# Small early reads of weight blocks on ScalarE's DMA queue, in a gated cross-attention block on eight cores

## The chip, the cores and the metric

The kernel runs on the 8 cores of one Trainium2 chip, one batch element a core, each with its own copies of the inputs in device memory. The time is device microseconds of the slowest core. The engines of a core are TensorE (PE in the profile, with its weight loads as PEld), VectorE (DVE), ScalarE (ACT), GpSimd (POOL) and SyncE (SP), which here issues all transfers; 16 DMA engines move the data.

## What is computed

Cut to what matters, for one batch element of 128 tokens and width 512:

```python
xn = layernorm(x)                      # 128 x 512
h  = rmsnorm(xn) * ln_weight
q, k, v = h @ w_q.T, ctx @ w_k.T, ctx @ w_v.T          # 32 heads of 128 each: 128 x 4096
score = softmax(mask(q_h @ k_h.T + position_bias_h))   # per head, 128 x 128
attn  = concat_h(score_h @ v_h)                        # 128 x 4096
x = x + tanh(g_xattn) * (xn + attn @ w_out.T)
y = layernorm(x)
out = x + tanh(g_ffn) * (y @ W_base.T + b_base + top-2-of-8 LoRA experts of y)
```

Everything is float32. The four weights `w_q`, `w_k`, `w_v` and `w_out` are 8 MB each and the position bias is 2 MB: some 38 MB are read once each by every core.

## The kernel before

The heads are taken in 8 groups of four. A group needs one block of 1 MB of each of the four weights (called K, Q, V and O with the group's number here: K0, Q0, V0, ..., O7) and 256 KB of bias. The list `BLOCKS` sets the order in which blocks are loaded: K0, Q0, V0, then for each group g from 1 to 7 Kg, Qg, Vg and O of the group before, and O7 last. In device memory block g of a weight is `tensor[g]`, 128 rows (one a partition) of 2048 numbers, so that rows lie 8 KB apart and blocks of one weight follow each other 1 MB apart.

SP issues every load in program order (`load`, line 206; `load_bias`, line 212; `x`, the context, and the small arrays from line 214 on). K0, Q0 and V0 come in four pieces of 256 KB, later blocks in two of 512 KB. Blocks go into a ring of 8 buffers; a block's load waits (lines 195 to 205) until the block that had the buffer has been used. ACT issues no DMA before the change.

PE works through the groups in a fixed order: K projection, transposes of the last group's probabilities, Q projection, attention product of the last group, half of V, the score products (line 547), the other half of V, and the output product of the last group. V and O blocks are multiplied in three passes with an upper and a lower part: ACT rounds the piece to the upper part (line 299, `upper`), DVE subtracts (line 377), and PE's products of V and O (line 514) wait for that. K and Q blocks go to PE as they land. The second half of V0 takes the split way too; its first half goes to PE as it is (line 529).

ACT's order in the loop over groups is: copy of the K projection, copy of the transposed probabilities (`copy_probabilities`), the two upper parts of V (`upper_block`), copy of the Q projection (its end lets PE start the score products), copy of the attention product, the upper parts of O, four exponentials, copy of V. At the start ACT waits for the context; DVE and GpSimd make the two normalisations of x, and PE starts with transposes of their result.

Of the kernel before, what the change touches and what calls it, by code (L numbers as in the profile page):

```python
# [14 lines left out]
P = 128  # L15
# [4 lines left out]
G = H // GH  # L20
# [17 lines left out]
LAST = G - 1  # L38
# [25 lines left out]
def flamingo_block(nc, x, ctx_t, mask, small, bias, w_k, w_q, w_v, w_o, w_base, w_lora, w_up, b_base, out):  # L64
    weights = {KEY: w_k, QUERY: w_q, VALUE: w_v, OUTPUT: w_o}
    stack = ExitStack()
    with stack:
        def sb(name, shape, dt=F32):
            return stack.enter_context(nc.sbuf_tensor(name, shape, dt))

        def sem(name):
            return stack.enter_context(nc.semaphore(name))
# [47 lines left out]
        hw = sb("hw", [P, ER])  # L120
        hwt = sb("hwt", [P, P])
        y_sb = sb("y_sb", [P, D])

        ps_k, ps_q, ps_v, ps_s, ps_pt, ps_at, ps_o, ps_free = [
            stack.enter_context(nc.psum_tensor(f"bank{n}", [P, W], F32)) for n in range(8)]
# [29 lines left out]
        lora_ps, route, ratio_ok, hw_ok, hwt_ps, hwt_ok, y_ps, y_ok = [  # L155
            sem(n) for n in ("lora_ps", "route", "ratio_ok", "hw_ok", "hwt_ps", "hwt_ok", "y_ps", "y_ok")]
        bg_ok, x1b_ok, stored = sem("bg_ok"), sem("x1b_ok"), sem("stored")

        lnw, gate = small_sb[:, 0:DC], small_sb[:, DC:DC + 2]
        HWT_AT = 2  # L160
        ROUTE_GAP = 2

        def cols(k):
# [25 lines left out]
        @block.sync  # L189
        def _(sp):  # L190
            def load(n, piece):
                kind, g = BLOCKS[n]
                own = chunks(n, piece)
                before = n - RAW_RING
                if before >= 0 and piece == 0:
                    if before == AT[VALUE, 0]:

                        sp.wait_ge(block_used, before + 1)
                    elif before in SPLIT:

                        sp.wait_ge(lower_ok, split_count(before, PIECES[before] - 1))
                    else:

                        sp.wait_ge(block_used, before + 1)
                src = weights[kind][g, :, W * own.start:W * own.stop].rearrange("p (c n) -> p c n", n=W)
                sp.dma_start(raw_of(n, piece), src).then_inc(raw_in[n % RAW_RING][piece], 16)  # L206

            def load_bias(g):
                if g >= 2:

                    sp.wait_ge(bm_ok, g - 1)
                sp.dma_start(bias_sb[:, g % 2, :, :], bias[g, :, :, :]).then_inc(bias_in[g % 2], 16)  # L212

            sp.dma_start(x_sb[:, :], x).then_inc(x_in, 16)
            sp.dma_start(ctx_raw[:, :, :], ctx_t).then_inc(ctx_in, 16)
            load(0, 0)
            sp.dma_start(small_sb[:, :], small).then_inc(small_in, 16)
            for piece in range(1, PIECES[0]):
                load(0, piece)
            sp.dma_start(mask8[:, :], mask).then_inc(mask_in, 16)  # L220
            for n in range(1, len(BLOCKS)):
                for piece in range(PIECES[n]):
                    load(n, piece)
                kind, g = BLOCKS[n]
                if n == AT[QUERY, 0]:
                    load_bias(0)
                if kind == KEY:
                    load_bias(g)
            sp.dma_start(lora_w[:, :, :].rearrange("p c n -> p (c n)"), w_lora).then_inc(lora_in, 16)
            sp.dma_start(base_w[:, :, :].rearrange("p c n -> p (c n)"), w_base).then_inc(base_in, 16)  # L230
            sp.dma_start(bb[:, :], b_base).then_inc(bb_in, 16)
            sp.dma_start(up_w[:, :], w_up).then_inc(up_in, 16)
            for n, own in enumerate(HALVES):
                sp.wait_ge(y_ok, n + 1)
                sp.dma_start(out[:, own], y_sb[:, own]).then_inc(stored, 16)
            sp.wait_ge(stored, 16 * len(HALVES))

        @block.gpsimd
        def _(pool):
# [51 lines left out]
        @block.scalar  # L291
        def _(act):
            def upper(n, piece):
                wait_loaded(act, n, piece)
                at = SPLIT.index(n)
                if at >= SPLIT_RING and piece == 0:

                    act.wait_ge(block_used, SPLIT[at - SPLIT_RING] + 1)
                act.activation(part_of(n, piece, 0), raw_of(n, piece), ACT.Copy).then_inc(upper_ok, 1)  # L299

            def upper_block(n):
                for piece in range(PIECES[n]):
                    if (n, piece) not in UNSPLIT:
                        upper(n, piece)

            def copy(dst, src, ready, count, done):
                act.wait_ge(ready, count)
                act.activation(dst, src, ACT.Copy).then_inc(done, 1)  # L308

            def copy_projection(dst, src, kind, g, done):  # L310
                copy(dst[:, :], src[:, :], block_used, AT[kind, g] + 1, done)

            def softmax_exp(g, n):
                act.wait_ge(nmax_ok, g + n + 1)
                for k in range(*parts(g)[n]):
                    last = act.activation(p_sb[:, cols(k)], p_sb[:, cols(k)], ACT.Exp, bias=nmax[:, k:k + 1],  # L316
                                          accum_out=sums[:, k:k + 1])
                last.then_inc(exp_ok, 1)

            def copy_probabilities(g, n):  # L320
                own = span(parts(g)[n])
                copy(pt_sb[:, own], ps_pt_of[n][:, own], pt_ps, g + n + 1, pt_ok)

            def attention_upper(g, n):
                own = span(parts(g)[n])
                copy(at_hl[:, 0, own], ps_at_of[n][:, own], at_ps, g + n + 1, at_hi_ok)

            act.wait_ge(ctx_in, 16)
            act.activation(ctx_hl[:, 0, :, :], ctx_raw[:, :, :], ACT.Copy).then_inc(ctx_hi_ok, 1)
            act.wait_ge(small_in, 16)  # L330
            act.activation(tg[:, :], gate, ACT.Tanh).then_inc(tanh_ok, 1)
            act.wait_ge(xt_ps, 1)
            for c in range(*PAIRS[0]):
                act.activation(xt[:, c, :], ps_xt[0][:, cols(c)], ACT.Copy, scale=lnw[:, c:c + 1]).then_inc(xt_ok[0], 1)
            act.wait_ge(gated_ok, 1)
            act.activation(acc[:, :], x_sb[:, :], ACT.Identity, bias=gated[:, 1:2], scale=gated[:, 0:1]).then_inc(acc_ok, 1)
            copy_projection(kt_sb, ps_k, KEY, 0, kt_ok)
            upper_block(AT[VALUE, 0])
            copy_projection(qt_sb, ps_q, QUERY, 0, qt_ok)
            softmax_exp(0, 0)  # L340
            copy_projection(v_sb, ps_v, VALUE, 0, v_ok)
            for g in range(1, G):
                copy_projection(kt_sb, ps_k, KEY, g, kt_ok)
                copy_probabilities(g - 1, 0)
                upper_block(AT[VALUE, g])
                if g == LAST:
                    upper(AT[OUTPUT, g - 1], 0)
                copy_projection(qt_sb, ps_q, QUERY, g, qt_ok)
                attention_upper(g - 1, 0)
                if g < LAST:  # L350
                    upper_block(AT[OUTPUT, g - 1])
                    softmax_exp(g, 0)
                else:
                    upper(AT[OUTPUT, g - 1], 1)
                    softmax_exp(g, 0)
                    softmax_exp(g, 1)
                copy_projection(v_sb, ps_v, VALUE, g, v_ok)
            upper(AT[OUTPUT, LAST], 0)
            copy_probabilities(LAST, 0)
            attention_upper(LAST, 0)  # L360
            copy_probabilities(LAST, 1)
            upper(AT[OUTPUT, LAST], 1)
            attention_upper(LAST, 1)

            copy(x1t[:, 0:DC // 2, :].rearrange("p c n -> p (c n)"), ps_x1t[0][:, HALVES[0]], x1t_ps, 1, x1t_ok[0])
            act.wait_ge(x1c_ok, 2)
            act.activation(y_sb[:, :], x1c[:, :], ACT.Square, accum_out=square[:, :]).then_inc(square_ok, 1)
            act.wait_ge(rstd1_ok, 1)
            act.wait_ge(route, ROUTE_GAP)
            act.activation(ratio[:, :], gap[:, :], ACT.Exp, scale=rstd1[:, 0:1]).then_inc(ratio_ok, 1)  # L370
            copy(hwt[:, :], ps_hwt[:, 0:P], hwt_ps, 1, hwt_ok)

        @block.vector
        def _(ve):
# [97 lines left out]
            link(ve.tensor_tensor(gap[:, :], top[:, 1:2], top[:, 0:1], ALU.subtract), wait=False)  # L472
            assert steps[0] == ROUTE_GAP
            link(ve.max_index(top_i[:, :], top[:, :], logits))
# [18 lines left out]
        def _(pe):  # L493
# [139 lines left out]
            for n, own in enumerate(HALVES):  # L633
                for c in range(DC):
                    if n == 1 and c == HWT_AT:
                        pe.wait_ge(hw_ok, 1)
# [65 lines left out]
```

## Time and profile before

| | |
|---|---|
| median of 3 runs | 151.68 us (151.54 to 153.1) |
| the profiled execution | 152.82 us |
| span of its slowest core (core 4) | 151.0 us |
| spans of the cores | 146.0 to 151.0 us |
| busy on core 4: PE, DVE, ACT, POOL | 136.8, 69.8, 71.0, 17.1 us |
| read by a core | 38.05 MB, 254 GB/s over the span |

The span runs from the first to the last instruction of a core; the time of an execution is that of the slowest core, and holds 1.82 us more than its span. The chain of waits is followed back from the last instruction: at each step to what released it. A group's stretch of PE work takes 14.9 us where nothing is waited for, so that eight of them make up most of the span.

### The profile page before, as it was taken

How to read it: one execution, taken by the hardware profiler on the slowest of the kernel's cores; microseconds unless marked ns; L12 is line 12 of the kernel's file. 1: busy time of each engine (PE TensorE's matmuls, PEld its weight loads, DVE VectorE, ACT ScalarE, POOL GpSimd, SP SyncE). 2: the span in 40 equal slices, each digit the busy share in tenths (PEclk: the TensorE clock that was granted, in tenths of full speed). 3: DMA queues.
4: the chain of work that ended last, by engine and by line, in shares of the span. 5: the costliest groups of instructions: out<-in, count | busy, mean ns of one | idle time of the engine just before them, and what ended most of it. 6: DMA issues, size and time to landing. Idle time of an engine off the chain costs nothing.

```text
span 151.0 us, 2712 instructions; the slowest of 8 cores (146.0 to 151.0 us)
## 1 busy us (share of the span) xinstructions
PE 136.8 (91%) x933; PEld 123.8 (82%) x933; DVE 69.8 (46%) x102; ACT 71.0 (47%) x149; POOL 17.1 (11%) x36
## 2 busy tenths in 40 slices
PE   6379948999999979999999999999999996999872
PEld 6379908998899859998999799989998996777751
DVE  0240015228623492368235923682367229964452
ACT  0530131657255625692467256924782378860210
POOL 2320301100020003002000030020000300030230
DMA  3999999999999999999999999999999985100002
GB/s 112 192 144 245 249 364 267 312 374 263 226 347 231 343 371 360 299 284 281 353 283 367 361 337 309 297 364 302 316 342 290 346 312 212 61 4 2 0 0 69
DMA packets 12685, 38.48 MB, mean 255 GB/s; under 512 B 1664, under 2 KB 1920, under 8 KB 12544
## 3 DMA queue, kind: packets, MB, share of 16 engines
q1 hardware_dynamic: 12672, 38.31, 82.0%
q8 instruction: 7, 0.11, 0.3%
q14 instruction: 6, 0.05, 0.1%
HBM read 38.05 MB, written 0.26 MB: 254 GB/s over the span
## 4 chain that ended last, share of the span: by engine, by line
PE 57%; SPq 17%; DMA 15%; DVE 4%; issue 3%; ACT 1%; DVEq 0%; ACTq 0%
PE bank L508 24%; PE bank L514 20%; DMA raw<-in_w_o 15%; SPq L206 14%; PE bank L558 4%; PE bank L547 3%; PE bank L539 2%; SPq L212 1%; PE bank L577 1%; DVE split L377 1%; DVE top_f L475 1%; ACT split L299 1%; PE bank L630 1%; PE bank L580 1%; DVE y_sb L490 1%
## 5 line engine op out<-in xcount | busy, mean ns | idle before, releaser
L377 DVE TENSOR_TENSOR split<-raw,split 128x1024 fp32r<-128x1024 f32 (+1 forms) x32 | 37.7, 1191 | 45.5 <-ACT split L299 45.3
L299 ACT ACTIVATE split<-raw 128x1024 fp32r<-128x1024 f32 (+1 forms) x32 | 32.5, 1030 | 15.7 <-DMA raw<-in_w_v 12.7
L508 PEld LDWEIGHTS bank<-ctx_raw,raw 128*128 128x128 f32 x256 | 31.9, 203 | 0.6
L508 PE MATMUL bank<-ctx_raw,raw 128*128 128x128 f32 x256 | 31.9, 286 | 0.0
L508 PE MATMUL bank<-xt,raw 128*128 128x128 f32 x256 | 29.9, 275 | 0.0
L508 PEld LDWEIGHTS bank<-xt,raw 128*128 128x128 f32 x256 | 29.2, 192 | 0.0
L514 PE MATMUL bank<-split,ctx_hl 128*128 128x512 f32 x90 | 24.3, 407 | 0.3 <-DVE split L377 0.3
L316 ACT ACTIVATE p_sb<-p_sb,nmax 128x128 f32<-128x128 f32 x32 | 12.5, 391 | 21.1 <-DVE nmax L399 21.1
L514 PE MATMUL bank<-split,at_hl 128*128 128x512 f32 x84 | 21.1, 396 | 1.1 <-DVE split L377 1.0
L254 POOL TENSOR_TENSOR bm<-bias_sb,mneg 128x512 f32<-128x512 f32 x8 | 10.2, 1279 | 96.0 <-DMA bias_sb<-in_bias 96.0
L514 PEld LDWEIGHTS bank<-split,at_hl 128*128 128x128 f32 x84 | 15.4, 188 | 5.2 <-issue 2.0
L514 PEld LDWEIGHTS bank<-split,ctx_hl 128*128 128x128 f32 x90 | 15.9, 189 | 3.2 <-issue 0.4
L308 ACT ACTIVATE kt_sb<-bank 128x512 f32<-128x512 f32 x8 | 4.8, 597 | 18.8 <-PE bank L508 18.8
L547 PEld LDWEIGHTS bank<-kt_sb,qt_sb 128*128 128x128 f32 x64 | 8.2, 191 | 4.1 <-issue 3.6
L547 PE MATMUL bank<-kt_sb,qt_sb 128*128 128x128 f32 x64 | 8.6, 277 | 2.6 <-ACT qt_sb L308 2.6
L558 PE MATMUL bank<-pt_sb,v_sb 128*128 128x128 f32 x64 | 8.7, 277 | 0.3 <-ACT pt_sb L308 0.3
L558 PEld LDWEIGHTS bank<-pt_sb,v_sb 128*128 128x128 f32 x64 | 7.9, 192 | 0.7 <-issue 0.7
L406 DVE RECIPROCAL rinv<-sums 128x4 f32<-128x4 f32 (+1 forms) x9 | 1.6, 174 | 12.9 <-ACT p_sb L316 12.9
L388 DVE TENSOR_TENSOR at_hl<-bank,at_hl 128x512 fp32r<-128x512 f32 (+1 forms) x9 | 5.7, 628 | 2.3 <-ACT at_hl L308 2.1
L409 DVE SCALAR_TENSOR_TENSOR p_sb<-p_sb,allowed,rinv 128x512 f32<-128x512 f32 (+1 forms) x9 | 6.2, 691 | 0.9
L396 DVE TENSOR_TENSOR p_sb<-bank,bm 128x512 f32<-128x512 f32 (+1 forms) x9 | 5.6, 625 | 1.3 <-PE bank L547 1.3
L399 DVE TENSOR_REDUCE nmax<-p_sb 128x4 f32<-128x512 f32 (+1 forms) x9 | 5.6, 627 | 0.9
(82 smaller groups left out, 89.7 us busy)
## 6 DMA issues: line engine op xcount, KB each, us to landing
raw<-in_w_o SPq DMA_DIRECT2D x16, 512.0 KB, 20.3
raw<-in_w_k SPq DMA_DIRECT2D x14, 512.0 KB, 19.4
raw<-in_w_q SPq DMA_DIRECT2D x14, 512.0 KB, 21.0
raw<-in_w_v SPq DMA_DIRECT2D x14, 512.0 KB, 20.1
bias_sb<-in_bias SPq DMA_DIRECT2D x8, 256.0 KB, 18.8
raw<-in_w_k SPq DMA_DIRECT2D x4, 256.0 KB, 6.0
raw<-in_w_q SPq DMA_DIRECT2D x4, 256.0 KB, 9.8
raw<-in_w_v SPq DMA_DIRECT2D x4, 256.0 KB, 9.5
```

The source lines that it names most:

```text
L206: sp.dma_start(raw_of(n, piece), src).then_inc(raw_in[n % RAW_RING][piece], 16)
L254: pool.tensor_tensor(bm[:, g % 2, :, :], bias_sb[:, g % 2, :, :], spread, ALU.add).then_inc(bm_ok, 1)
L299: act.activation(part_of(n, piece, 0), raw_of(n, piece), ACT.Copy).then_inc(upper_ok, 1)
L316: last = act.activation(p_sb[:, cols(k)], p_sb[:, cols(k)], ACT.Exp, bias=nmax[:, k:k + 1], accum_out=sums[:, k:k + 1])
L377: ve.tensor_tensor(part_of(n, piece, 1), raw_of(n, piece), part_of(n, piece, 0).bitcast(F32), ALU.subtract).then_inc(lower_ok, 1)
L388: ve.tensor_tensor(at_hl[:, 1, own], ps_at_of[n][:, own], at_hl[:, 0, own].bitcast(F32), ALU.subtract).then_inc(at_lo_ok, 1)
L396: ve.tensor_tensor(p_sb[:, own], ps_s_of[n][:, own], bm[:, g % 2, heads, :].rearrange("p h k -> p (h k)"), ALU.add).then_inc(scored, 1)
L409: ve.scalar_tensor_tensor(own, own, allowed[:, 0:1], rinv[:, heads].unsqueeze(2).to_broadcast([P, part[1] - part[0], P]), ALU.mult, ALU.mu ...
L508: mm = pe.matmul(dst[:, cols(h)], raw[:, n % RAW_RING, c, cols(h)], tokens[:, c, :], start=c == 0 and h == 0, stop=c == DC - 1 and h == GH ...
L514: mm = pe.matmul(dst, left[a], right[b], start=first and n == 0, stop=last and n == 2, skip_group_check=True)
L547: last = pe.matmul(ps_s_of[n][:, cols(h)], qt_sb[:, cols(h)], kt_sb[:, cols(h)], start=True, stop=True)
L558: last = pe.matmul(ps_at_of[n][:, cols(h)], v_sb[:, cols(h)], pt_sb[:, cols(h)], start=True, stop=True)
```

## The change

ACT issues small DMAs that read two numbers of each of the 128 rows of a block into a scratch tile `touch`, which nothing else reads. At the start it issues five, ahead of its first wait: of K0, Q0, V0, bias 0 and O0. In groups 1, 3 and 5, after the copy of the probabilities and ahead of the upper parts of V, it issues four: of K, Q, V and O of the next group (2, 4 and 6). All 17 count into one semaphore, `touched`, on which SP alone waits, at its end. No other instruction, buffer or wait is changed.

```diff
+        touch = sb("touch", [P, 5, G, 2])
+        touched = sem("touched")
+        TOUCHES = 5 + 4 * ((G - 1) // 2)
...
             sp.wait_ge(stored, 16 * len(HALVES))
+            sp.wait_ge(touched, 16 * TOUCHES)
...
+            def early_read(n, tensor, g):
+                act.dma_start(touch[:, n, g, :], tensor[g, :, 0:2]).then_inc(touched, 16)
+            for n, tensor in enumerate((w_k, w_q, w_v, bias.rearrange("g p h k -> g p (h k)"), w_o)):
+                early_read(n, tensor, 0)
             act.wait_ge(ctx_in, 16)
...
             for g in range(1, G):
                 copy_projection(kt_sb, ps_k, KEY, g, kt_ok)
                 copy_probabilities(g - 1, 0)
+                if g % 2 == 1 and g < LAST:
+                    for n, tensor in enumerate((w_k, w_q, w_v)):
+                        early_read(n, tensor, g + 1)
+                    early_read(4, w_o, g + 1)
                 upper_block(AT[VALUE, g])
```

On ACT, at the program's start, the row before and then the rows of the change (a name in brackets is the semaphore waited for):

```order
L329 ACTIVATE ctx_hl<-ctx_raw 128x512 [waits ctx_in]
```

```order
L335 DMA touch<-in_w_k 128x2
L335 DMA touch<-in_w_q 128x2
L335 DMA touch<-in_w_v 128x2
L335 DMA touch<-in_bias 128x2
L335 DMA touch<-in_w_o 128x2
L340 ACTIVATE ctx_hl<-ctx_raw 128x512 [waits ctx_in]
```

The five DMAs stand ahead of ACT's first wait. On ACT in group 1 (`pt_sb` is the copy of the probabilities, `split` the upper part of V1, `qt_sb` the copy of the Q projection), before and then with the change:

```order
L308 ACTIVATE pt_sb<-bank 128x512 [waits pt_ps]
L299 ACTIVATE split<-raw 128x1024 [waits raw_in5_0]
L299 ACTIVATE split<-raw 128x1024 [waits raw_in5_1]
L308 ACTIVATE qt_sb<-bank 128x512 [waits block_used]
```

```order
L313 ACTIVATE pt_sb<-bank 128x512 [waits pt_ps]
L335 DMA touch<-in_w_k 128x2
L335 DMA touch<-in_w_q 128x2
L335 DMA touch<-in_w_v 128x2
L335 DMA touch<-in_w_o 128x2
L304 ACTIVATE split<-raw 128x1024 [waits raw_in5_0]
L304 ACTIVATE split<-raw 128x1024 [waits raw_in5_1]
L313 ACTIVATE qt_sb<-bank 128x512 [waits block_used]
```

Four DMAs stand between the copy of the probabilities and the first upper part; groups 3 and 5 read alike, and no other engine's work has moved.

## Rows read from the trace of the kernel before

**Rows 1.** Page's first line, and the cores: span and clock of each.

```profile
span 151.0 us, 2712 instructions; the slowest of 8 cores (146.0 to 151.0 us)
...
core 1: 146.7 us, clock 0.999
core 2: 146.0 us, clock 1.000
...
core 4: 151.0 us, clock 1.000
```

**Rows 2.** Chain of waits, core 2: start us, us, what.

```profile
9.94 8.99 DMA raw<-in_w_v
```

**Rows 3.** Chain of waits, core 4.

```profile
28.22 23.30 DMA raw<-in_w_o
...
54.19 2.98 PE bank L514 x12
```

**Rows 4.** PE's timeline, core 2 then 4: start, us, instruction, [idle before <-releaser].

```profile
20.91 1.13 PE L547 MATMUL bank<-kt_sb,qt_sb 128*128 128x128 f32 x8 [0.57 <-ACT qt_sb L308]
...
20.50 1.10 PE L529 MATMUL bank<-raw,ctx_raw 128*128 128x512 f32 x2 [1.04 <-DMA raw<-in_w_v]
23.05 1.13 PE L547 MATMUL bank<-kt_sb,qt_sb 128*128 128x128 f32 x8 [1.45 <-ACT qt_sb L308]
```

**Rows 5.** Windows, core 1: stretch, us, busy PE/PEld/DVE/ACT/POOL, PEclk, DMA share, GB/s.

```profile
30.50:34.50 4.00, 4.00 (x32) 3.74 (x31) 3.06 (x3) 3.08 (x5) 0.00 (x0) 1.00 0.99 210
45.00:49.00 4.00, 4.00 (x33) 3.78 (x33) 2.63 (x3) 3.52 (x5) 0.00 (x0) 1.00 1.04 354
58.50:62.50 4.00, 4.00 (x38) 4.00 (x37) 2.29 (x2) 2.96 (x5) 0.00 (x0) 1.00 0.98 221
73.00:77.00 4.00, 4.00 (x38) 4.00 (x37) 1.89 (x2) 2.96 (x5) 0.00 (x0) 1.00 0.96 317
86.50:90.50 4.00, 4.00 (x38) 4.00 (x37) 0.49 (x1) 2.62 (x4) 0.00 (x0) 1.00 0.98 234
101.00:105.00 4.00, 4.00 (x39) 4.00 (x38) 0.15 (x2) 2.22 (x4) 0.00 (x0) 1.00 0.98 304
```

**Rows 6.** Windows, core 4, the start.

```profile
7.00:9.50 2.50, 1.16 (x6) 1.19 (x7) 0.56 (x1) 0.56 (x4) 1.32 (x5) 1.00 1.01 84
...
11.00:13.50 2.50, 2.50 (x14) 2.50 (x14) 0.29 (x1) 0.00 (x0) 0.30 (x1) 1.00 0.87 139
13.50:20.00 6.50, 5.96 (x47) 5.13 (x46) 0.00 (x0) 0.60 (x1) 1.27 (x1) 1.00 0.99 293
```

**Rows 7.** Timeline of SP's queue, core 4: start, us of issuing, transfer.

```profile
1.07 0.39 SPq L214 DMA_DIRECT2D x_sb<-in_x  x1
...
1.98 0.42 SPq L206 DMA_DIRECT2D raw<-in_w_k  x1
...
53.13 2.16 SPq L206 DMA_DIRECT2D raw<-in_w_q  x2
```

**Rows 8.** Timeline of core 4's start, DVE and ACT.

```profile
5.00 0.69 DVE L414 BATCH_NORM_STATS2 stats<-x_sb 128x6 f32<-128x512 f32 x1 [3.67 <-DMA x_sb<-in_x]
5.14 1.28 ACT L329 ACT_TABLE_LOAD   x1 [5.14 <-DMA ctx_raw<-in_ctx_t]
```

**Rows 9.** Timelines of ACT, DVE and PE, core 4, group 3.

```profile
61.33 0.59 ACT L308 ACTIVATE pt_sb<-bank 128x512 f32<-128x512 f32 x1
61.81 1.06 ACT L299 ACTIVATE split<-raw 128x1024 fp32r<-128x1024 f32 x1
...
62.97 1.23 DVE L377 TENSOR_TENSOR split<-raw,split 128x1024 fp32r<-128x1024 f32 x1 [3.44 <-ACT split L299]
...
65.40 1.64 PE L514 MATMUL bank<-split,ctx_hl 128*128 128x512 f32 x6
```

**Rows 10.** DMA issues, core 4: transfer, count, KB each, median us to landing.

```profile
raw<-in_w_k SPq DMA_DIRECT2D x14, 512.0 KB, 19.4
...
small_sb<-in_small SPq DMA_DIRECT2D x1, 3.0 KB, 4.3
```

## The prediction

> **What bounds the kernel now.** I read the cores first, then the chain of waits on a fast and on the slowest core, then PE's idle time at the start, and last the rate of the DMAs in short windows. Rows are of the profiled execution, whose time is 152.82 us for a span of 151.0 [rows 1], so 1.82 us lie outside the span; it stands 1.14 us above the median of 151.68.
>
> The cores do the same work, but core 2 takes 146.0 us and core 4 takes 151.0 [rows 1]. On core 2 the chain's last wait for data ends at 9.94 + 8.99 = 18.93 us, with V0 [rows 2]; its first score products then start at 20.91 [rows 4], and from there the end is 146.0 - 20.91 = 125.1 us away, all of it PE's own work and short copies. That is what the work takes when data never fail. On core 4 the first score products start at 23.05 [rows 4], 2.14 us later, because PE waited 1.04 us for V0 and 1.45 for a copy that stands behind V0's upper parts on ACT. From there it needs 151.0 - 23.05 = 127.95, that is 2.86 more than core 2: its chain waits for O1 until 28.22 + 23.30 = 51.52 us, and PE resumes at 54.19 [rows 3]. So the time is that of the cores whose stream of weights is late, first at V0 and then again.
>
> Why is it late? Core 4's stream moves 293 GB/s from 13.5 to 20 us, but only 84 from 7 to 9.5 and 139 from 11 to 13.5 [rows 6], with the DMA engines busy. Later the dips have a period. On core 1, windows of 4 us about the time at which the loads come to K2, K4 and K6 show 210, 221 and 234 GB/s, and about K3, K5 and K7 354, 317 and 304 [rows 5]. Blocks lie 1 MB apart, so the dips come with every second megabyte of a weight: as if the first access to each 2 MB cost something. (That is my reading of the rows; no row names a cause.) The change reads a little of each such stretch ahead of the loads: of block 0 of all five arrays at the start, of blocks 2, 4 and 6 of the four weights a group early.
>
> **The change, part by part.**
>
> *Issuing, at the start.* A DMA issue with nothing in its way takes SP 0.39 to 0.42 us [rows 7], with the step to the next (1.98 - 1.07) / 2 = 0.46. ACT's five take about 2.3 us from about 1.1, and it waits for the context until 5.14 anyway [rows 8]: nothing. If the context came at once, 1 us of this would show.
>
> *Issuing, in groups 1, 3 and 5.* Four take 1.85 us on ACT's sequencer, between the copy of the probabilities and V's first upper part. The copy runs beside it: the part starts 61.81 - 61.33 = 0.48 us behind the copy now [rows 9], so it moves by about 1.85 - 0.35 = 1.5, a little of the copy being its own dispatch. Its cover is DVE's lower part ending at 62.97 + 1.23 = 64.20 and PE using it at 65.40 [rows 9]: 1.20 us. So 0.3 us a group shows on a core that is never short of data, 0.9 in all; where V is late the issues hide in that wait. Behind V's parts on ACT stand the copies of Q and of the attention product, and O's parts; each has as much room or more, so they add nothing of their own.
>
> *The transfers themselves.* 17 times 128 pieces of 8 bytes, 2 KB in all each. The nearest row is the small array of 3 KB, which lands 4.3 us after its issue [rows 10], behind other loads. Their bytes are nothing beside 38 MB; what each costs the DMA engines depends on whether the access is a first one, next. Nobody waits for them: SP does at its end, over 50 us after the last.
>
> *The first accesses at the start.* No row shows one from a second queue. Bounds: on core 4 the two dips lost 2.5 x (1 - 84/293) = 1.78 us and 2.5 x (1 - 139/293) = 1.31 us [rows 6]. The early reads of K0, Q0 and V0 go out within 1 us of each other, K0's 0.9 us ahead of its load (1.98 against 1.07 [rows 7]). At best all dips go; at worst all stay. I take it that accesses in flight together wait together, so that one dip stays, moved 0.9 us forward, and the other goes: the stream gains 1.31 + 0.9 = 2.2 us. The price is that x and the context are then in flight in that dip. x ends DVE's wait now at 5.00 [rows 8]; it is late by something between 0 and the whole dip of 1.78, and I take half, 0.9. The first score products of a core that has its data can start at 20.91 - 0.57 = 20.34, since 0.57 was still a wait for V0's parts [rows 4]; with x late by 0.9 that is 21.25.
>
> *The first accesses of blocks 2, 4 and 6.* K's windows at 210, 221 and 234 GB/s average 222, the others 325 [rows 5], so each loses 4 x (1 - 222/325) = 1.27 us. An early read overtakes loads that wait 19.4 us from issue to landing [rows 10] only if ACT's queue is served beside SP's. Between 0 and all of it goes; I take half, 1.9 us over three groups, since the early read has a dip of its own.
>
> **Sum.** Every core then has its first score products at about 21.25 and ends, with data in time, at 21.25 + 125.1 = 146.35; the issues in groups add 0.9: 147.25. Core 4's remaining lateness was 2.86; it now asks for data 23.05 - 21.25 = 1.8 us sooner, and gets them 2.2 + 1.9 = 4.1 sooner: 2.86 + 1.8 - 4.1 = 0.56 is left, and falls mostly in groups where ACT's issues wait too. I count 0.15: **147.4 in span, 149.2 us with what lies outside.** That is a level built on the fast cores, so the profiled execution's extra 1.14 does not enter it. This case alone reaches from 147.3 (x not late, no cost in groups: 20.34 + 125.1 + 1.82) to 150.8 (x late by 1.78, 0.9 in groups, a further 1.0 for data late again).
>
> **The rivals.**
>
> *Nothing is gained.* Either the dips are not first accesses, or the engine that meets one is held for as long whoever asks, so that the dip is moved and not removed. For it: core 4's dips at the start lie 4 us apart [rows 6], in a time in which loads of several arrays stand in the queue, so that no one access can be pointed at. Against it: the period of two blocks, in rows that alternate six times without exception. The slow cores stay data-bound, ACT's issues hide in their waits: 151.7 to 152.6, 151.9 likeliest.
>
> The Trainium skill, page "HBM Reference", section "Latency", gives 0.2 us for an access on average and 2 us under high load; by that rule the slow stretches would be load and not first accesses, and the early reads would change nothing, which is this rival. The trace so far bears against it: the core moves 84 GB/s in the dip and 293 after it [rows 6], so the slow stretch is not the one with most of its own load.
>
> *x is held by the early reads* (slower). If one engine serves both queues and stops at the first access, all five wait in front of x's pieces. Both dips then fall on x: 1.78 + 1.31 = 3.1 us. Core 4 has 1.04 + 1.45 = 2.49 us of room there [rows 4], so this decides from 2.5 us on; 0.6 goes over, and with 0.9 in groups and no gain in the stream the median moves by 1.5 and more: 153.6 us.
>
> By the Trainium skill, page "DMA: Bandwidth & Descriptors", section "Queues, rings and completion order", the queues of SP and ACT have a ring each on the same 16 DMA engines, and an engine takes packets from its rings in turn. No run here shows it. By that rule the early reads do overtake SP's waiting loads, and do share an engine with x.
>
> *ACT's issues wait behind SP's* (slower). SP's issues take 2.16 / 2 = 1.08 us in full flow, not 0.42 [rows 7], as its queue is full. If an issue of ACT meets the same, four take 4.3 us: V's part is 4.3 - 0.48 = 3.84 late against 1.20 of room, 2.64 a group, 7.9 in all; PE is then so late that data never are: 146.35 + 7.9 + 1.82 = 156.1. It decides from about 0.70 us an issue, where 3 x (4 x 0.70 - 1.68) = 3.4 us use up the gain and the 0.9 already counted. For it: nothing shows that the two queues issue independently. Against it: SP's wait looks like that for room in its own queue, and ACT's is empty.
>
> **Chances.** The gain as forecast 0.53, nothing gained 0.24, x held 0.10, ACT's issues held 0.13. About 1%, 1.5 us, can be told from no change in this kernel: faster is below 150.2, slower above 153.2. Of the first case 0.47 lies below 150.2 and 0.06 within 1%; the second lies within; the third and fourth are slower but for 0.01. So faster 0.47, the same 0.31, slower 0.22. The range, 147.0 to 153.8, takes in the first three cases and leaves out the fourth and some ends.
>
> **What would show it.** Right: spans of all cores close together at 146 to 148; on every core first score products at 20.3 to 22; no dip in the windows of K2, K4 and K6, above 280 GB/s; no chain that waits for O1 at 51 us; ACT's issues of 0.4 to 0.5 us; V's first lower part in groups 1, 3 and 5 at most 0.5 us late for PE. Wrong: dips as before (nothing gained); DVE waiting for x until 7.5 us or later (x held); ACT's issues of 0.7 us and more with PE waiting for DVE's `split` in groups 1, 3 and 5 (issues held).

## The result, and the profile after

The changed kernel takes 159.05 us (median of 4, 158.38 to 171.61), the kernel before in the same session 152.39 (151.54 to 153.23). The ratio is 1.048, 95% interval [1.042, 1.055]: slower by some 7 us, where 149.2 was forecast. The profiled execution took 158.38 us.

Ratios leave out executions over 1.5% above the kernel's fastest, among them all in which two or more cores ran at a granted clock of 0.8 to 0.9; where hardly any is left no ratio is given, and only cores whose clock stayed near 1 are compared.

Three of the cores of after: span and mean granted clock.

```profile
core 0: 154.7 us, clock 0.999
...
core 4: 156.8 us, clock 0.967
...
core 6: 150.6 us, clock 1.000
```

Before, the shortest core took 146.0 and the longest 151.0 [rows 1]; now the shortest, core 6, takes 150.6. The chain of waits of core 4 (start us, us, what) says where; of its 223 pieces these tell it apart from before.

```profile
3.87 2.94 SPq L209
...
13.40 8.83 DMA raw<-in_w_v
...
24.24 1.13 PE bank L562 x8
...
30.88 0.34 ACTq L335
...
34.64 1.06 ACT split L304
35.80 1.24 DVE split L392
37.16 1.63 PE bank L529 x6
38.79 0.89 PE bank L562 x8
...
100.68 2.27 PE bank L529 x6
102.95 1.71 PE bank L562 x8
```

Before, the chain waited for O1 until 51.52 [rows 3]. Now, in group 1, it goes through ACT's queue at L335, the early reads: L304 and L392 are the halves of V's split, L529 PE's use of them. The same passage stands in the chain at 62.87 and at 94.43. ACT's timeline of group 1 on core 4 shows what is in it.

```profile
2.96 0.45 ACTq L335 DMA_DIRECT2D touch<-in_w_o  x1
...
30.88 0.34 ACTq L335 DMA_DIRECT2D touch<-in_w_k  x1
30.93 0.59 ACT L313 ACTIVATE pt_sb<-bank 128x512 f32<-128x512 f32 x1
31.25 1.39 ACTq L335 DMA_DIRECT2D touch<-in_w_q  x1
32.66 1.17 ACTq L335 DMA_DIRECT2D touch<-in_w_v  x1
33.86 0.68 ACTq L335 DMA_DIRECT2D touch<-in_w_o  x1
34.64 2.00 ACT L304 ACTIVATE split<-raw 128x1024 fp32r<-128x1024 f32 x2 [3.12 <-issue]
```

At the start an issue takes 0.45 us, as SP's do [rows 7]. In a group the first takes 0.34, but the four together 0.34 + 1.39 + 1.17 + 0.68 = 3.58 (3.1 and 3.5 in groups 3 and 5). So V's first part begins 34.64 - 30.93 = 3.71 us behind the copy of the probabilities, where it was 0.48 [rows 9]: 3.23 later, against 1.20 of room. That leaves 2.0 for PE to wait; its row among the waits (us in total, times, longest) agrees.

```profile
PE bank L529 <- DVE split L392: 5.4, 3, 1.9
```

On the eight cores this wait is 3.4 to 5.4 us, where the kernel before has 0 to 3.2. On core 4 a second loss follows the third of these waits. Windows of core 4 around 101 us (stretch, us, busy PE/PEld/DVE/ACT/POOL, PEclk, DMA share, GB/s):

```profile
98.80:100.60 1.80, 0.00 (x0) 0.00 (x0) 1.29 (x2) 1.80 (x4) 0.00 (x0) 1.00 0.91 292
...
101.40:102.20 0.80, 0.80 (x3) 0.65 (x3) 0.80 (x3) 0.80 (x2) 0.00 (x0) 0.53 0.89 341
...
103.80:104.60 0.80, 0.80 (x6) 0.80 (x5) 0.74 (x1) 0.00 (x0) 0.00 (x0) 0.50 0.95 369
```

PE did nothing from 98.80 to 100.60, worked again, and was then granted 0.50, 1.2 GHz instead of 2.4, until after 104.6. In the chain its two groups took 2.27 and 1.71 us there, against 1.63 and 0.89 in group 1: 1.5 us lost. Cores 1 and 7 show the same, after 2.03 and 2.56 us of waiting; cores 0 and 5 waited 2.38 and 2.29 there and kept their clock.

The ledger of core 4: first score products at 24.24, 125.1 from there when nothing is late (the prediction's figure of core 2 of before), 5.4 of PE's waits, 1.5 of clock: 156.2 of the 156.8.

And the stream? Behind the waits of PE the loads run later than before, so that a block's window moves with it. Counted by the bytes that the DMA engines had moved, core 1's K2, K4 and K6 went in from 31.4 to 35.9, 59.3 to 63.7 and 87.3 to 91.6 us before, and from 32.8 to 37.4, 62.5 to 65.3 and 90.7 to 94.3 now. Windows of core 1 about K2, O1, K4, Q4, K6 and Q6, in this order:

```profile
30.50:34.50 4.00, 3.07 (x26) 2.86 (x26) 1.78 (x2) 2.94 (x5) 0.00 (x0) 1.00 1.03 250
...
45.00:49.00 4.00, 4.00 (x39) 4.00 (x38) 1.80 (x2) 3.08 (x5) 0.00 (x0) 1.00 0.91 247
...
62.50:66.50 4.00, 3.51 (x25) 3.08 (x25) 2.88 (x3) 4.00 (x6) 0.00 (x0) 1.00 0.96 366
66.50:70.50 4.00, 4.00 (x23) 3.44 (x22) 3.63 (x5) 1.00 (x2) 0.00 (x0) 1.00 0.73 256
...
90.50:94.50 4.00, 4.00 (x38) 4.00 (x37) 0.00 (x0) 0.81 (x2) 0.00 (x0) 1.00 1.03 292
94.50:98.50 4.00, 1.97 (x10) 1.53 (x10) 2.81 (x3) 3.97 (x6) 0.00 (x0) 0.89 0.89 258
```

K4 and K6, at 221 and 234 GB/s before [rows 5], now go in at 366 and 292. But Q4 and Q6 behind them show 256 and 258, and O1 247, where the kernel before had 354 in the window at 45 [rows 5]; its windows at 66.5 and 94.5 read so:

```profile
66.50:70.50 4.00, 4.00 (x26) 3.51 (x25) 1.96 (x4) 2.02 (x9) 1.31 (x1) 1.00 0.97 323
...
94.50:98.50 4.00, 4.00 (x21) 3.32 (x20) 3.58 (x4) 1.00 (x2) 2.27 (x1) 1.00 1.02 336
```

So K4's dip stands at the next weight block, Q4, and K6's in part at Q6. Nothing is gained: by the count of bytes the loads of groups 2, 4 and 6 take 16.0, 14.4 and 14.8 us (medians of the eight cores), before 15.1, 14.5 and 14.1. K2's own megabyte takes core 1 4.6 us as before, and the DMA issues of core 4 between 30 and 42 us (transfer, queue, count, KB, median us from issue to landing) show why an early read comes too late for K2:

```profile
raw<-in_w_k SPq DMA_DIRECT2D x2, 512.0 KB, 23.5
...
touch<-in_w_k ACTq DMA_DIRECT2D x1, 1.0 KB, 8.1
```

(The blocks of K issued in this stretch are K3's.) Issued at 30.88, the early read lands at 39.0; K2's own first piece, in the queue since 21.1, lands at 39.4. An early read moves 128 pieces of 8 bytes, 1.0 KB, not the 2 KB of the prediction.

The start did not become earlier either. First score products over the cores: 21.2 to 24.3 us, before 20.9 to 23.05; x is not late (3.8 to 4.6 us), but PE now waits up to 2.2 us for K0. On core 4 one of SP's issues of K0 took 2.94 us, as the chain above shows; before, the three issues there took 1.38 together, and a long one stood among Q0's, 4.44 for four. V0's pieces land 1.1 to 1.2 us later than before on that core.

### The profile page after: what moved, and what is told of

It reads as the page before. It is cut to its first block, busy times and chain, and to the rows that moved or that the text cites. A ratio compares the mean times of both kernels' runs of the same rounds, so it can differ in the third digit from the quotient of the medians.

```text
span 156.8 us, 2730 instructions; the slowest of 8 cores (150.6 to 156.8 us)
## 1 busy us (share of the span) xinstructions
PE 139.0 (89%) x933; PEld 125.6 (80%) x933; DVE 69.3 (44%) x102; ACT 70.2 (45%) x149; POOL 16.9 (11%) x36
## 4 chain that ended last, share of the span: by engine, by line
PE 65%; SPq 7%; ACTq 6%; DMA 6%; DVE 5%; ACT 4%; issue 3%; DVEq 0%
PE bank L529 26%; PE bank L523 25%; ACTq L335 6%; DMA raw<-in_w_v 6%; PE bank L562 5%; SPq L209 5%; PE bank L573 3%; ACT split L304 2%; DVE split L392 2%; PE bank L554 2%; PE bank L592 1%; SPq L215 1%; ACT pt_sb L313 1%; ACT kt_sb L313 1%; DVE top_f L490 1%
## 5 line engine op out<-in xcount | busy, mean ns | idle before, releaser
L392 DVE TENSOR_TENSOR split<-raw,split 128x1024 fp32r<-128x1024 f32 (+1 forms) x32 | 36.9, 1187 | 48.8 <-ACT split L304 48.8
L304 ACT ACTIVATE split<-raw 128x1024 fp32r<-128x1024 f32 (+1 forms) x32 | 31.5, 1028 | 14.2 <-issue 5.8
L523 PEld LDWEIGHTS bank<-ctx_raw,raw 128*128 128x128 f32 x256 | 32.4, 206 | 3.0 <-issue 2.4
L523 PE MATMUL bank<-ctx_raw,raw 128*128 128x128 f32 x256 | 32.6, 290 | 2.2 <-DMA raw<-in_w_k 2.2
L529 PE MATMUL bank<-split,ctx_hl 128*128 128x512 f32 x90 | 25.2, 418 | 5.4 <-DVE split L392 5.4
L529 PEld LDWEIGHTS bank<-split,ctx_hl 128*128 128x128 f32 x90 | 16.4, 195 | 8.7 <-issue 5.8
L259 POOL TENSOR_TENSOR bm<-bias_sb,mneg 128x512 f32<-128x512 f32 x8 | 10.3, 1286 | 100.0 <-DMA bias_sb<-in_bias 59.3
L529 PE MATMUL bank<-split,at_hl 128*128 128x512 f32 x84 | 20.9, 394 | 0.0
L529 PEld LDWEIGHTS bank<-split,at_hl 128*128 128x128 f32 x84 | 15.6, 188 | 3.4
L562 PEld LDWEIGHTS bank<-kt_sb,qt_sb 128*128 128x128 f32 x64 | 9.1, 209 | 2.9 <-issue 2.2
L562 PE MATMUL bank<-kt_sb,qt_sb 128*128 128x128 f32 x64 | 9.4, 295 | 1.4 <-ACT qt_sb L313 1.4
L424 DVE SCALAR_TENSOR_TENSOR p_sb<-p_sb,allowed,rinv 128x512 f32<-128x512 f32 (+1 forms) x9 | 6.8, 759 | 0.9
L313 ACT ACTIVATE qt_sb<-bank 128x512 f32<-128x512 f32 x8 | 4.7, 588 | 3.2 <-PE bank L523 3.1
```

The lines of the kernel that those rows point to most:

```text
L259: pool.tensor_tensor(bm[:, g % 2, :, :], bias_sb[:, g % 2, :, :], spread, ALU.add).then_inc(bm_ok, 1)
L392: ve.tensor_tensor(part_of(n, piece, 1), raw_of(n, piece), part_of(n, piece, 0).bitcast(F32), ALU.subtract).then_inc(lower_ok, 1)
L424: ve.scalar_tensor_tensor(own, own, allowed[:, 0:1], rinv[:, heads].unsqueeze(2).to_broadcast([P, part[1] - part[0], P]), ALU.mult, ALU.mu ...
L523: mm = pe.matmul(dst[:, cols(h)], raw[:, n % RAW_RING, c, cols(h)], tokens[:, c, :], start=c == 0 and h == 0, stop=c == DC - 1 and h == GH ...
L529: mm = pe.matmul(dst, left[a], right[b], start=first and n == 0, stop=last and n == 2, skip_group_check=True)
L562: last = pe.matmul(ps_s_of[n][:, cols(h)], qt_sb[:, cols(h)], kt_sb[:, cols(h)], start=True, stop=True)
```

## The experiments

Two theories were open at first. **Issues**: ACT's issues in groups 1, 3 and 5 take long, V's parts are late, and that alone is the loss. **Stream**: the early reads slow the loads. Beside them stood the question whether first accesses exist at all. Of each edit the diff shows the lines that matter; the five reads at the start stand only in the first kernel and in the one with SP's queue kept short.

**Start reads only.**

```diff
-                if g % 2 == 1 and g < LAST:
-                    for n, tensor in enumerate((w_k, w_q, w_v)):
-                        early_read(n, tensor, g + 1)
-                    early_read(4, w_o, g + 1)
```

> Only the five early reads at the start. Theory A (the loss is ACT's issues in groups 1, 3 and 5 being held beside SP's full queue): no wait of PE for DVE's split of V in groups 1, 3, 5; the small array and K0 still land 2 to 4 us later as with the change; 151 to 153.5 us. Theory B (the early reads' transfers crowd out or delay the loads, whatever ACT does): most of the loss stands here already, 155 us or more.

Ratio to the kernel before 0.999 [0.991, 1.007], from three of its ten executions; the medians of all are 156.9 and, for the kernel before on that chip, 155.52 us. PE's wait for DVE's split is 0.2 to 2.2 us on the eight cores, within what the kernel before has. The five reads at the start gain nothing and cost little: the loss is in the groups. That they cost nothing is not shown, as in this profile the first score products come at 20.9 to 26.0 us.

**Group reads only**, run twice, on two chips.

```diff
-            for n, tensor in enumerate((w_k, w_q, w_v, bias.rearrange("g p h k -> g p (h k)"), w_o)):
-                early_read(n, tensor, 0)
```

> Only the twelve early reads of groups 1, 3 and 5. Theory A: four issues take 2 to 4 us a group, PE waits 1 to 2 us a group for DVE's split, 156 to 158.5 us, and x, the small array and K0 land as before the change. Theory B: the loss is mostly at the start, 153 us or less.

> The twelve early reads of groups 1, 3 and 5 alone, none at the start. Theory A (their issues hold ACT ahead of V's upper parts, and nothing is gained in the loads): the whole loss of the change, 1.035 to 1.06 of the kernel before. Theory B (the five reads at the start carry a good part): 1.02 or less.

Medians 166.0 and 168.46 us, against 155.52 and 155.38 of the kernel before on those chips; in the profiles cores 0, 1, 4 and 5 of the first run and 0 to 3 of the second had granted clocks of 0.875 to 0.935. The one execution of each in which all cores stayed above 0.95 took 158.83 and 161.01. On the four cores of the second profile that kept 0.967 to 0.989, spans are 153.3 to 161.0 and PE waits for the split 3.8 to 8.1 us. The loss is there without the start reads. Why the low clock came in most executions of these, and in one of four of the full change, isn't known.

**Block 0 again in place of new blocks**, in groups 1, 3, 5 and also 7.

```diff
-                if g % 2 == 1 and g < LAST:
+                if g % 2 == 1:
...
-                        early_read(n, tensor, g + 1)
-                    early_read(4, w_o, g + 1)
+                        early_read(n, tensor, 0, g)
+                    early_read(4, w_o, 0, g)
```

> Early reads in groups 1, 3, 5 and also 7, but always of block 0, which has been read long ago, and none at the start. If SP's full queue holds ACT's issues: issues of 0.5 to 1.0 us on average in groups 1, 3 and 5 as in the change, and again of 0.35 to 0.5 us in group 7 if SP has issued its last load by then; 156 to 158.5 us. If the first access holds the issue: 0.35 to 0.5 us each everywhere, PE waits at most 0.3 us a group, 152 to 153 us.

170.22 us median, again with cores at a low clock. What it was made for is the length of an issue on an address that was read long before. In groups 1, 3 and 5 the first takes 0.33 to 0.40, the others 0.5 to 2.1: as in the change, so the issue isn't held by a first access. In group 7 no loads are issued beside it; core 7 there:

```profile
135.72 0.33 ACTq L335 DMA_DIRECT2D touch<-in_w_k  x1
...
136.08 1.87 ACTq L335 DMA_DIRECT2D touch<-in_w_q  x1
137.98 0.45 ACTq L335 DMA_DIRECT2D touch<-in_w_v  x1
```

Mostly 0.45 to 0.7, yet one of 1.87 on this core and of 1.1 to 2.0 on five others, with SP silent.

**Six spare copies on ACT, no reads**: the delay alone.

```diff
-                    for n, tensor in enumerate((w_k, w_q, w_v)):
-                        early_read(n, tensor, g + 1)
-                    early_read(4, w_o, g + 1)
+                    for n in range(6):
+                        act.activation(spare[:, n, :], ctx_raw[:, :, :].rearrange("p c n -> p (c n)"), ACT.Copy)
```

> No early read at all: in groups 1, 3 and 5 ACT makes six spare copies of 128x512 in the same place, some 3.0 us as the four held issues take. Theory A (the loss in groups is ACT's time ahead of V's upper parts and nothing else): PE waits 1 to 2 us for DVE's split in each of these groups, 3 to 6 us slower than the kernel before on the same chip, as with the early reads. Theory B (the transfers themselves cost): within 1% of the kernel before.

170.85 us median against 152.11, with die 1 (cores 4 to 7) at 0.855 to 0.922 in the profile and all six runs near that time. Die 0 (cores 0 to 3) kept its clock. Its median in the spans of this kernel, then of the kernel before, profiled once more on the same chip:

```profile
die 0 (median of its cores): 154.4 us, clock 0.978
```

```profile
die 0 (median of its cores): 148.1 us, clock 0.983
```

6.3 us more, or 5.6 against the median of that chip's 13 executions of the kernel before (148.8), without one byte read early. ACT's timeline of core 0 in group 3, and PE's wait on the same core:

```profile
61.28 0.59 ACT L310 ACTIVATE pt_sb<-bank 128x512 f32<-128x512 f32 x1
61.76 3.22 ACT L349 ACTIVATE spare<-ctx_raw 128x512 f32<-128x512 f32 x6
64.88 1.99 ACT L301 ACTIVATE split<-raw 128x1024 fp32r<-128x1024 f32 x2
```

```profile
PE bank L519 <- DVE split L382: 5.7, 4, 1.8
```

64.88 - 61.28 = 3.60 us behind the copy, and 5.7 us of waits: core 4 of the change had 3.71 and 5.4. Time of ACT ahead of V's parts is enough for a loss of this size.

**One read a group in place of four.**

```diff
-                    for n, tensor in enumerate((w_k, w_q, w_v)):
-                        early_read(n, tensor, g + 1)
-                    early_read(4, w_o, g + 1)
+                    early_read(0, w_k, g + 1)
```

> One early read (of K) in groups 1, 3 and 5 instead of four, none at the start. Theory A: the first issue of a group took 0.3 to 0.4 us in every run so far and runs beside the copy of the probabilities, so PE waits for nothing new: within 1% of the kernel before. Theory B: a quarter of the loss of four reads, 1 to 1.5 us slower.

Ratio 1.004 [0.9997, 1.008]: inside the room of 1.20 us nothing shows. On core 4 the three issues take 0.38, 0.34 and 0.33. So the first of a batch is short, and a batch of one has no others. It also gains nothing: the reads land 7.4 to 9.3 us after issue.

**The same reads where ACT is idle**, two by two, away from V's parts.

```diff
+                    if g in (2, 4):
+                        early_read(0, w_k, g + 2)
+                        early_read(1, w_q, g + 2)
...
+                if g in (2, 4):
+                    early_read(2, w_v, g + 2)
+                    early_read(4, w_o, g + 2)
```

> The twelve early reads of blocks 2, 4 and 6 stand where ACT waits anyway: in groups 0, 2 and 4 two ahead of the exponentials (it waits 2.8 us there) and two behind the copy of V (1.2 to 1.9 us). Theory A: the issues cost nothing there; if the early reads help the loads, 148 to 150.5 us and no dip about K4 and K6; if they only move the dips, 151 to 152.5. Theory B: 154 us or more.

The same four reads stand in group 0 too, for the blocks of group 2. Ratio 1.033 [1.021, 1.045]. On core 4 the pair of V and O in that group issues so:

```profile
25.46 0.33 ACTq L335 DMA_DIRECT2D touch<-in_w_v  x1
...
25.83 1.92 ACTq L335 DMA_DIRECT2D touch<-in_w_o  x1
```

Again the first short and the second long. PE's waits for the split fall to between 1.1 and 3.9 us. But K2 and K4 dip as before: by the count of bytes their megabytes take 4.2 to 5.1 and 3.3 to 4.2 us on the eight cores (kernel before 3.8 to 4.6 and 3.5 to 4.3), and the loads of group 1 take 15.4 us instead of 13.8. With the issues out of the way no gain appears, and a loss stays.

**The reads in SP's own queue**, behind the second piece of Q.

```diff
+                if kind == QUERY and g % 2 == 1 and g < LAST:
+                    for m, tensor in enumerate((w_k, w_q, w_v)):
+                        early_read(m, tensor, g + 1)
+                    early_read(4, w_o, g + 1)
```

> The twelve early reads of blocks 2, 4 and 6 stand in SP's own queue, behind the loads of Q1, Q3 and Q5, so that ACT issues nothing and they are read in order, some 8 us of stream ahead of K2, K4 and K6. Theory A, and early reads that help: no dip at K2, K4, K6, even groups' streams as short as the odd ones', 1 to 2% faster than the kernel before. Theory A, and dips that only move: within 1% of the kernel before, PE without new waits. Theory B: 2% slower or more.

156.73 to 166.68 us in four runs, before 152.11. On core 0 the two pieces of K4 now land 1.2 and 1.5 us behind the piece before them, without a dip; over the cores its megabyte takes 2.9 to 4.0 us by the count of bytes, and K2's and K6's 3.5 to 4.7, no better than before. And on core 3 no load completes between Q3's at 59.8 and the early read of O at 64.6, V3's first piece comes at 65.8, and PE waits for the split 1.3 to 5.6 us over the cores. From Q's last piece to V's it takes 6.2 us in group 1 and 5.1 in group 3 (medians), in the kernel before on that chip 2.5 and 3.0. So the early reads cost time in the queue that makes them, and most dips stay.

**The reads from POOL.** The same four, by `pool.dma_start`, in groups 0, 2 and 4.

> The twelve early reads of blocks 2, 4 and 6 issued by GpSimd, behind the masked bias of groups 0, 2 and 4, so that neither ACT nor SP is held. If the early reads help once nobody is held: no dips at K4 and K6 and 0.98 to 0.99 of the kernel before. If the dip only moves to where the early reads are served: 0.995 to 1.02, with the dips a group earlier, and PE waiting for data where they come while data are short.

Ratio 1.024 [1.007, 1.040]: slower, by an amount that isn't settled. ACT and SP are free of the issues, and the reads land in 5.1 to 10.5 us. An issue takes POOL 0.53 to 0.56 us on every core (0.77 for the very first), with none held, in the same flow of loads. But the dips stay: on core 1 K2 and K4 go in at 275 and 270 GB/s (windows of 4 us from 33.0 and 62.5, where their bytes move), and K3 and K5 are slower as well (3.7 and 3.8 us for the megabyte, medians of the cores, against 3.2 and 3.35 in the kernel before). No gain, from a queue that holds nobody, and a loss in which ACT has no part.

**SP's queue kept short**: a load is issued only four ahead.

```diff
-                before = n - RAW_RING
+                before = n - 4
```

> The change, with each block's load held until the block four before it has been used (eight before), so that SP keeps at most some 9 loads in flight and no longer fills its queue. If ACT's issues were held by SP's full queue: each of the twelve takes 0.3 to 0.5 us as at the start, four together under 2.0 us. If by something else: 0.5 to 1.6 us each as with the change. Its time says nothing, loads come later.

161.66 us in the profiled execution; loads land 9.1 to 9.6 us after issue instead of some 20. If SP's full queue held ACT's issues, they should now be 0.4 to 0.5. Core 3's ACT, then SP, around 97 us:

```profile
94.82 0.34 ACTq L335 DMA_DIRECT2D touch<-in_w_k  x1
...
95.19 1.20 ACTq L335 DMA_DIRECT2D touch<-in_w_q  x1
96.42 2.78 ACTq L335 DMA_DIRECT2D touch<-in_w_v  x1
```

```profile
94.35 0.80 SPq L209 DMA_DIRECT2D raw<-in_w_k  x2
95.24 1.16 SPq L215 DMA_DIRECT2D bias_sb<-in_bias  x1
98.36 1.88 SPq L209 DMA_DIRECT2D raw<-in_w_q  x2
```

Most of SP's own issues are short again (0.80 / 2 = 0.40), which they are not in full flow [rows 7]; ACT's are not. Its second issue ends within 0.01 us of SP's long one of the bias (95.19 + 1.20 and 95.24 + 1.16), as if one thing held both; but of the 2.78 us of the third, 1.9 pass with no issue of SP beside it. The full queue is not the cause, or not the only one.

**Do first accesses exist? Two blocks only.** No early reads; every load takes block 0 or 1 of its weight, so that from group 2 on all addresses were read before.

```diff
-                src = weights[kind][g, :, W * own.start:W * own.stop].rearrange("p (c n) -> p c n", n=W)
+                src = weights[kind][g % 2, :, W * own.start:W * own.stop].rearrange("p (c n) -> p c n", n=W)
```

> The kernel before, but each load of a weight's block g reads block g mod 2, so that after group 1 no load meets a stretch for the first time (the results of groups 2 to 7 are those of other weights). If the dips come with the first access to each 2 MB of a weight: the windows about K2, K4 and K6 rise from 210 to 235 GB/s to 300 or more, no core's chain waits for O1 at 50 us, 148 to 150 us. If they come with something else of the program's period: dips as before, 151 to 152.5 us.

154.73 us median against 155.70. Core 1's windows of K2 and K4, and under them those of the kernel before in its latest profile (150.62 us, on another chip):

```profile
30.50:34.50 4.00, 4.00 (x37) 3.85 (x35) 0.59 (x1) 1.86 (x3) 0.00 (x0) 1.00 1.03 373
...
58.50:62.50 4.00, 4.00 (x38) 4.00 (x37) 0.33 (x1) 1.96 (x4) 0.00 (x0) 1.00 0.99 328
```

```profile
30.50:34.50 4.00, 3.21 (x25) 2.92 (x24) 2.32 (x2) 3.31 (x5) 0.00 (x0) 1.00 0.99 261
...
58.50:62.50 4.00, 4.00 (x38) 4.00 (x37) 1.38 (x2) 2.98 (x4) 0.00 (x0) 1.00 1.04 250
```

These windows start a little ahead of the blocks; where the bytes of K2 and K4 move (from 33 and 61 us) the rates are 312 and 332 GB/s, in the kernel before 253 and 251. On all eight cores K2, K4 and K6 take 2.9 to 3.5 us by the count of bytes. So the dips are gone where the addresses are old, and that bears out the reading of the period; K2, K4 and K6 read block 0 there, so an even place alone does not make a dip. It also says what there is to win: with no first access left after group 1 three of its four runs took 152.26, 154.49 and 154.97 us, 0.7 to 3.4 less than the median before; in the fourth, 170.67, four cores had granted clocks of 0.81 to 0.87.

**Blocks in the order 0, 2, 4, 6, 1, 3, 5, 7**, no early reads.

```diff
-                src = weights[kind][g, :, W * own.start:W * own.stop].rearrange("p (c n) -> p c n", n=W)
+                src = weights[kind][(0, 2, 4, 6, 1, 3, 5, 7)[g], :, W * own.start:W * own.stop].rearrange("p (c n) -> p c n", n=W)
```

> The kernel before, but the groups read the weights' blocks in the order 0, 2, 4, 6, 1, 3, 5, 7 (the bias in its own order, so that the results are those of other pairs). If the dips come with the first access to each 2 MB: dips about K1, K2 and K3, and none about K4 to K7; more of them while data are short, 152 to 155 us. If they come with every second group of the program: dips about K2, K4 and K6 as before, 151 to 152.5 us.

Ratio 1.000 [0.992, 1.008]. The alternation is gone: by the count of bytes groups 1 to 7 load in 14.3, 15.6, 15.3, 15.0, 14.4, 13.6 and 14.8 us. The groups that load longest lie early, as first accesses to a new 2 MB in groups 1 to 3 would have them, shifted by one; K6 takes long without a reason of that kind. It leans the same way, not cleanly.

**All 32 blocks in one array in the order of the loads**, no early reads.

```diff
-                src = weights[kind][g, :, W * own.start:W * own.stop].rearrange("p (c n) -> p c n", n=W)
+                src = w_all[n, :, W * own.start:W * own.stop].rearrange("p (c n) -> p c n", n=W)
```

> No early reads; the kernel before with the 32 blocks laid out in one array in the order in which they are loaded, so that a new stretch of 2 MB begins with every second load instead of with four loads in a row of every second group. If each first access costs by itself: the alternation of the groups' K windows goes (all at 270 to 320 GB/s), the start has fewer first accesses ahead of V0, 0.985 to 1.0 of the kernel before. If the dips come with something else: K2, K4 and K6 dip as before and the time is the same.

Ratio 1.014 [1.002, 1.026]. Where the bytes of K2, K4 and K6 move on core 1 (3 us from 35.5, 63.5 and 91.5) the rates are 351, 348 and 352 GB/s, where the kernel before has 210, 221 and 234 [rows 5], and on the eight cores they take 2.9 to 3.7 us. So the dips hang on where a block lies. There are as many stretches of 2 MB as before, now spread over the loads: O0 and Q1 take longest (4.2 and 3.8 us, medians). Spreading them by layout makes nothing faster. Of the kernels here that read all their blocks none beats the kernel before.

So both theories hold in part. ACT's time ahead of V's parts is enough for a loss of the size of the change's, and one issue, which fits the room, costs nothing that can be told. But early reads that ACT does not make, or makes where it waits, still cost 2.4% and more, and that part comes from the reads and their loads. How much of the change's 4.8% it is was not told apart.

## Why the prediction was wrong

**The issues in the groups** are the step that failed first: the term of 1.85 us for four was 3.1 to 3.6 on core 4 and 1.9 to 4.1 over the cores. It was taken from SP's 0.46 a step at an idle start, and ACT's own issues at the start bear that out with 0.45; in a group only the first of a batch is short. The arithmetic behind the term held in group 1: 3.23 us later against 1.20 of room gives 2.0, measured 1.9 (1.5 and 1.9 in groups 3 and 5). The sum of 0.9 became 5.4 on core 4. The upper bound was in the text, SP's 1.08 an issue, as a rival at 0.13; it was set low because ACT's queue is empty. That it waits less there was a guess. The rival's effect came true (156.1 forecast, 159.05 measured); its cause is not borne out, as with SP's queue short the issues stayed long. What holds the later issues of a batch is open: not a first access (block 0 again), not SP's full queue alone, and POOL's issues are not held beside the same loads.

The Trainium skill, page "DMA: Bandwidth & Descriptors", section "Issuing engines are not separate DMA queues", says that issuing from several engines only saves the issuer's time, usually small beside the transfer. Both hold here: 3.58 us of issues against landings of 8.1 to 9.9; small beside the transfer is still three times the room of 1.20.

**The first accesses** were read rightly from the period, as far as the runs go, and gained nothing. The two-block and the one-array kernels show that dips depend on the address; that a first access makes them fits both and is not shown by itself. The 1.9 us of gain for groups 2, 4 and 6 fell on "an early read has a dip of its own, half is left": all of it was left. In the change K4's dip stands one weight block later, as the rival "moved and not removed" says; in the other placements (SP, POOL, ACT in idle places) K2's and most of the others stay where they were. That nothing is gained holds in all of them; that the dip moves is shown for the change alone. The Trainium skill, page "HBM Reference", section "Latency", was cited with it, by whose 0.2 to 2 us an access the slow stretches would be load alone; the kernels with old addresses or another layout speak against that, since they move as many bytes and their K2, K4 and K6 do not dip.

**The start** failed too: the gain of 2.2 us counted for it was not seen, and V0 came 1.1 to 1.2 us later on core 4. The start reads alone give 0.999 [0.991, 1.007]. Nor was x late, against the 0.9 counted; on core 4 the small array and K0 were instead. That SP's own issues could be held longer beside the early reads was put at nothing. Which of the start's dips are first accesses was not tried by itself.

**The level of core 4**: 147.4 was forecast and 156.8 came. First score products 24.24 for 21.25 make 3.0 of it, PE's waits 5.4 for 0.9 another 4.5, the clock 1.5; the remaining 0.4 is the 0.6 that the ledger leaves over, less the 0.15 counted for late data. (The upper end of the forecast case, 150.8, adds up to 150.9 by its own terms.)

**What the listed signs said.** "ACT's issues of 0.7 us and more with PE waiting for DVE's `split` in groups 1, 3 and 5", a sign of being wrong, came, and it decided. Of the signs of being right K windows above 280 GB/s came for K4 and K6, and no gain with them, so that this sign could not tell a dip that is gone from one that is moved.

## What to carry to other kernels

Price an instruction that issues a DMA by the state in which it will run, not by the engine's issues at an idle start, and then compare the sum with the room of the instruction behind it: here four issues had 1.20 us of room and one fitted. Before a cost is moved to another queue, remove it (old addresses, another layout): that shows about what moving it can bring, here 0.7 to 3.4 us in 155. And a rate is read where the block's own bytes move, not at the time at which they moved in another kernel.

## What was not expected of the hardware

Of a batch of issues on ACT beside full-rate loads, the first takes 0.33 to 0.40 us, and those behind it 0.45 to 2.78, also with SP silent (1.87) or its queue short (2.78); POOL's take 0.53 to 0.56 throughout. A read of 1 KB lands 5 to 18 us after its issue beside 300 GB/s of loads, from whichever of three queues; the loads take about 20. By the turns between queues that the prediction cites (the Trainium skill, "DMA: Bandwidth & Descriptors", "Queues, rings and completion order") a read of ACT's does pass SP's waiting loads, 8.1 us against 23.5, though far from at once.

The granted clock: after an idle PE of 1.8 to 2.6 us it fell to 0.50 for some 3 us on three cores, not after 2.3 and 2.4 on two others, and not after waits of 1.5 to 1.9 on core 4 earlier. At the start it stood at 0.50 from about 9 us on for 3 to 7 us on five of the eight cores, in the kernel before as in the change. With spare copies on ACT cores 4 and 5 stood at 0.81 from 40 us on in the profile, 6 and 7 from 103, and all six runs took 169.5 to 172.3 us; with the group reads alone it was cores 0, 1, 4 and 5, from 73. So in these two profiles it came by pairs of cores, not by dies. The kernel before did not do so in any of 13 runs on the first of these chips, and in three of 13 on the other, with one pair each. What leads from short waits of PE to that is open.
